# The sum over d as two row tiles of 64 rows, in two places of a ring of six PSUM banks

## The chip, the core and the metric

The kernel runs on one core of a Trainium2 chip. TensorE (PE) multiplies matrices into PSUM, which has eight banks of 512 fp32 values per partition; VectorE (DVE) and ScalarE (ACT) read PSUM; GpSimd (POOL) works on SBUF; SyncE (SP) issues most DMAs. The metric is the device time of one execution in microseconds, as the median of several runs. TensorE's granted clock is 1.2 or 2.4 GHz; the profile shows it as 0.50 or 1.00 of full speed.

## The reference

`x` has the shape (1024, 39, 16): 1024 samples, F = 39 fields, D = 16 positions d. Three layers are computed one after the other; each takes the products of the fields of `x` with the rows of the layer before:

```python
for idx, s in enumerate([128, 128, 128]):
    w = weights[idx].reshape(39, fk, s)
    out = jnp.einsum('bid,bjd,ijs->bsd', x0, xk, w) + biases[idx][None, :, None]
    outs.append(out)
    xk = out
return jnp.sum(jnp.concatenate(outs[1:], axis=1), axis=-1)
```

Only the second and the third layer go to the output, each summed over d. For the third, the sum over d is taken before the weights: with G[j, i, b] = sum over d of xk[b, j, d] * x[b, i, d], its output is the sum over i and j of w2[i, j, s] * G[j, i, b]. The sum of the second layer is the same sum with a row of ones in place of a field.

## The kernel before

The 16384 pairs (b, d) are the rows of the work. 128 rows (8 samples of 16 positions) are a batch, and 4 batches (512 rows) are a chunk; there are 32 chunks, c = 0 to 31, and 128 batches.

- **Layer 0** (`layer0`, L381) makes the first layer of a whole chunk in seven fp32 matmuls of 512 columns into the bank `o0_p`. It runs a chunk ahead. ACT then writes the high part `o0h` (`split_o0`, L255) and DVE the low part `o0l` (`split_low`, L328), both before the next chunk may start.
- **Layer 1** (`group`, L390) makes, for each batch, ten groups q = 0 to 9 of four fields (three in the last). A group is three f32r matmuls of 512 (384) columns into one PSUM bank. The groups of DVE (q = 0, 2, 4, 5, 7, 9) are multiplied and added up from PSUM by `mac_group` (L335), one instruction for each field; those of ACT (q = 1, 3, 6, 8) are scaled into SBUF by `scale_group` (L260) and added by POOL, which also adds DVE's sums and writes `o1t`, the second layer of this batch.
- **The sum over d** (`g_sum`, L414) is one fp32 matmul for each batch: the stationary operand is `o1t` (128 rows by 128), the moving one `xd`, a block-diagonal matrix of 128 rows and 8 blocks of 40 columns (39 fields and a column of ones). So 7/8 of what it streams is zero. Each fp32 matmul is two instructions on the engine here (two passes). The result of 320 columns goes to the bank `g_p`, and ACT copies it to `gs` (`copy_g`, L273).
- **Layer 2** (`layer2`, L427) multiplies `gs` by w2, 39 matmuls at three places on the way and once at the end.

All orders are written out by hand. TensorE runs through 40 slots of a chunk (ten groups of four batches); at slots 9, 13, ... 33 a `layer0` of the next chunk is put ahead of the group, and behind group 7 of a batch stands `g_sum` of the batch before it. DVE has the pairs for `layer0` at slots 0, 4, ... 24 and `split_low` at slot 37, ahead of the macs of group 7 in the last batch; ACT has `split_o0` behind group 6 of the last batch (slot 36), and `copy_g` ahead of group 8.

The groups write into a ring of `RING = 5` banks, group g = 10 b + q in bank g % 5. Before it writes, a group waits (L399 to L404) until DVE (`mac_done`) or ACT (`t_ready`) has read the group five places earlier. `g_p`, `o0_p` and `y2_p` are the other three of the eight banks.

Of the kernel before, what the change touches and what calls it, by code (L numbers as in the profile page):

```python
# [4 lines left out]
B, F, D, S = 1024, 39, 16, 128  # L5
# [3 lines left out]
HB = 512  # L9
# [13 lines left out]
NQ = -(-F // 4)  # L23
ACT_GROUPS = (1, 3, 6, 8)
DVE_GROUPS = tuple(q for q in range(NQ) if q not in ACT_GROUPS)
RING = 5
ZR = 3
POOL_OPS = 6
SLOTS = BPC * NQ
# [11 lines left out]
PE_G = 7  # L41
# [37 lines left out]
def cin_kernel(nc: bass.Bass, xr, xt, w0, b0, w1, b1, w2, b2, out):  # L79
# [4 lines left out]
    with ctx:  # L84
        def sb(name, shape, dt=f32):
            return ctx.enter_context(nc.sbuf_tensor(name, shape, dt))
# [10 lines left out]
        b1row = sb("b1row", [128, S])  # L97
        ones = sb("ones", [128, BPC])
        xn = sb("xn", [128, NB, F])
        xd = sb("xd", [128, 2, BPC, GB, FX])  # L100
        xa = sb("xa", [R3, 2, CH])
        xs = sb("xs", [R3, NT, CH])
        z = sb("z", [R3, ZR, CH])
# [11 lines left out]
        w0b = tm[0:R3, 0:2, :].rearrange("p a b -> p (a b)")[:, 0:NT * S].rearrange("p (t s) -> p t s", t=NT)  # L115

        p_p = [ctx.enter_context(nc.psum_tensor(f"p{k}", [128, HB], f32)) for k in range(RING)]
        g_p = ctx.enter_context(nc.psum_tensor("g_p", [128, HB], f32))
        o0_p = ctx.enter_context(nc.psum_tensor("o0_p", [128, CH], f32))
        y2_p = ctx.enter_context(nc.psum_tensor("y2_p", [128, HB], f32))  # L120

# [26 lines left out]
        def _(sp):  # L148
# [12 lines left out]

            def load_diagonal(c):
                if c >= 2:
                    sp.wait_ge(g_summed, (c - 1) * BPC)
                for b in range(GB):
                    sp.dma_start(xd[D * b:D * b + D, c % 2, :, b, 0:F],
                                 xt[D * b:D * b + D, c * BPC:(c + 1) * BPC, :]).then_inc(xd_in[c % 2], 16)

            def store_y1(k):
                at, n = (ENDS[k] - BATCHES[k]) * GB, BATCHES[k] * GB  # L170
                sp.wait_ge(g_ready, ENDS[k])
                sp.dma_start(out[0:S, at:at + n], gs[:, F, 0:n]).then_inc(y1_stored, 16)

            def store_y2(k):
# [17 lines left out]
            with nc.allow_non_contiguous_dma(reason="single ones, once"):  # L192
                for k in range(2):
                    for b in range(GB):
                        sp.dma_start(xd[D * b:D * b + D, k, :, b, F:FX], ones[0:D, :]).then_inc(ones_in, 16)
            load_diagonal(0)
            load_diagonal(1)
            sp.dma_start(w2s[:, :, :], w2.rearrange("(i j) s -> j i s", j=128)).then_inc(w2_in, 16)
# [16 lines left out]
        @block.gpsimd  # L215
        def _(pool):
            pool.memset(w0b, 0.0).then_inc(zeroed, 1)  # L217
            pool.memset(ones[:, :], 1.0).then_inc(ones_set, 1)
            pool.memset(xd[:, :, :, :, :], 0.0).then_inc(ones_set, 1)
            for q in (1, 3):  # L220
                low_weights(pool, q)

            for b in range(NB):
                n = b * POOL_OPS
                pool.wait_ge(t_ready, 4 * b + 2)
                pool.tensor_tensor(su[:, :], tm[:, 0, :], tm[:, 1, :], ALU.add).then_inc(pool_done, 1)  # L226
                for k in (2, 3):
                    pool.wait_ge(t_ready, 4 * b + k + 1)
                    pool.wait_ge(pool_done, n + k - 1)
                    pool.tensor_tensor(su[:, :], su[:, :], tm[:, k, :], ALU.add).then_inc(pool_done, 1)  # L230
                pool.wait_ge(pool_done, n + 3)
                pool.tensor_tensor(hs[:, :, :].rearrange("p a s -> p (a s)"), su[:, 0:2 * S], su[:, 2 * S:4 * S],  # L232
                                   ALU.add).then_inc(pool_done, 1)
                pool.wait_ge(pool_done, n + 4)
                pool.wait_ge(mac_done, (b + 1) * ND)
                pool.tensor_tensor(hs[:, :, :], hs[:, :, :], acc[:, b % 2, :, :], ALU.add).then_inc(pool_done, 1)  # L236
                pool.wait_ge(pool_done, n + 5)
                if b >= 2:
                    pool.wait_ge(g_summed, b - 1)
                pool.tensor_tensor(o1t[:, b % 2, :], hs[:, 0, :], hs[:, 1, :], ALU.add).then_inc(pool_done, 1)  # L240

        @block.scalar
        def _(act):
# [16 lines left out]
            def scale_group(b, q):  # L260

                g, k = b * NQ + q, ACT_GROUPS.index(q)
                if b:
                    act.wait_ge(pool_done, (b - 1) * POOL_OPS + max(k, 1))
                elif k == 0:
                    act.wait_ge(w0_ready, 2)
                act.wait_ge(p_ready, g + 1)
                for j, i in enumerate(fields_of(q)):
                    mul = act.activation(tm[:, k, S * j:S * j + S], p_p[g % RING][:, S * j:S * j + S], ACT.Copy,  # L269
                                         scale=xn[:, b, i:i + 1])  # L270
                mul.then_inc(t_ready, 1)

            def copy_g(b):  # L273
                k, n = batch_of(b)
                if k and n == 0:
                    act.wait_ge(y1_stored, k * 16)
                act.wait_ge(g_summed, b + 1)
                at = n * GB
                act.activation(gs[:, :, at:at + GB], g_p[:, 0:GB * FX].rearrange("p (b f) -> p f b", b=GB),  # L279
                               ACT.Copy).then_inc(g_ready, 1)  # L280

            def finish_y2(k):
                act.wait_ge(y2_summed, k + 1)
# [33 lines left out]
        def _(dve):  # L317
# [17 lines left out]
            def mac_group(b, q):  # L335
# [2 lines left out]
                dve.wait_ge(p_ready, g + 1)  # L338
                for j, i in enumerate(fields_of(q)):
                    n = DVE_FIELDS.index(i)  # L340
                    src, dst = p_p[g % RING][:, S * j:S * j + S], acc[:, b % 2, n % 2, :]
                    if n == 0 and b >= 2:
                        dve.wait_ge(pool_done, (b - 2) * POOL_OPS + 5)
                    if n == 1:
# [35 lines left out]
        def _(pe):  # L380
            def layer0(c, t):  # L381
# [3 lines left out]
                if t == 0 and c:  # L385
                    pe.wait_ge(o0l_ready, c)
                pe.matmul(o0_p[:, :], w0s[0:p, t, :], z[0:p, u % ZR, :], start=(t == 0), stop=(t == NT - 1))\  # L387
                  .then_inc(z_used, 1)

            def group(b, q):  # L390

                g, c = b * NQ + q, b // BPC
# [6 lines left out]
                if g >= RING:  # L399
                    user = g - RING  # L400
                    if user % NQ in ACT_GROUPS:
                        pe.wait_ge(t_ready, taken(user))
                    else:
                        pe.wait_ge(mac_done, macs(user))  # L404
# [3 lines left out]
                dst = p_p[g % RING][:, 0:S * len(fields_of(q))]  # L408
# [5 lines left out]
            def g_sum(b):  # L414

                c, k = b // BPC, b % BPC
                pe.wait_ge(pool_done, (b + 1) * POOL_OPS)
                if k == 0:
                    pe.wait_ge(xd_in[c % 2], (c // 2 + 1) * 16 * GB)
                if b == 0:  # L420
                    pe.wait_ge(ones_in, 2 * GB * 16)
                if b:
                    pe.wait_ge(g_ready, b)
                pe.matmul(g_p[:, 0:GB * FX], o1t[:, b % 2, :], xd[:, c % 2, k, :, :].rearrange("p b f -> p (b f)"),  # L424
                          start=True, stop=True).then_inc(g_summed, 1)

            def layer2(k, fields):  # L427

                n = BATCHES[k] * GB
                if fields[0] == 0:  # L430
                    pe.wait_ge(g_ready, ENDS[k])
# [50 lines left out]
```

## Time and profile before

| | us |
|---|---|
| Median of 3 runs (1281.54 to 1282.68) | 1282.3 |
| Profiled execution | 1280.59 |
| its span | 1278.8 |
| TensorE busy in it | 1230.5 (96%) |
| DVE busy | 981.1 (77%) |
| POOL busy | 811.9 (63%) |
| ACT busy | 659.9 (52%) |

The span runs from the first to the last instruction of the program. Busy times of TensorE come from records whose ends are modelled: a matmul's record is longer than its place in a stream of matmuls, so that the step from one start to the next tells more than the length. PEld is TensorE's weight load, which stands ahead of each matmul and overlaps the one before. The first 60 us and the last 25 us are start and end; between them the same four-batch pattern repeats 31 times, with layer 2 put in at three places.

### The profile page before, as it was taken

The page shows a single profiled execution, that of the slowest core. Times are in us where ns is not written, and L with a number is a line of the kernel's source. Part 1 is how long each engine was busy: PE and PEld are TensorE (multiplying, and loading weights), DVE is VectorE, ACT ScalarE, POOL GpSimd, SP SyncE. Part 2 cuts the span into 40 slices and gives each one's busy share as a digit, 9 for nine tenths or more (in the row PEclk, how much of TensorE's full clock was granted, in tenths as well). Part 3 has the DMA queues.
Part 4 walks back from the last instruction along what each step waited for, and adds up shares of the span by engine and source line. Part 5 has one row for each costly group of instructions (what it writes and reads, how often), then busy time and mean ns, then how long its engine had stood idle before and what let it go on. Part 6 is the DMA issues. An engine that isn't in the chain of part 4 may idle for free.

```text
span 1278.8 us, 19202 instructions
## 1 busy us (share of the span) xinstructions
PE 1230.5 (96%) x4856; PEld 911.5 (71%) x4856; DVE 981.1 (77%) x3206; ACT 659.9 (52%) x2218; POOL 811.9 (63%) x777
## 2 busy tenths in 40 slices
PE   2699999999999999999999999999999999999997
PEld 1477777777777777777777777777777777777777
DVE  2688888888887388888888887388888888887482
ACT  1455555555555255555555555255555555554361
POOL 1477666767676267666776776267766676766272
PEclk9899999999999999999999999999999999999996
DMA  9711222221111111122222111111122222210000
GB/s 217 216 38 39 59 61 61 62 61 56 45 39 47 53 51 36 53 60 61 61 61 61 49 49 38 53 54 38 39 59 61 60 62 61 56 53 21 6 1 2
DMA packets 70094, 72.19 MB, mean 56 GB/s; under 512 B 32366, under 2 KB 39903, under 8 KB 69855
## 3 DMA queue, kind: packets, MB, share of 16 engines
q1 hardware_dynamic: 63312, 67.63, 19.2%
q10 hardware_dynamic: 6671, 3.34, 1.3%
q8 instruction: 38, 0.62, 0.2%
q14 instruction: 73, 0.60, 0.2%
HBM read 69.86 MB, written 1.05 MB: 55 GB/s over the span
## 4 chain that ended last, share of the span: by engine, by line
PE 95%; DMA 2%; ACTq 1%; issue 1%; POOL 0%; ACT 0%; DVE 0%; POOLq 0%; DVEq 0%
PE p L410 23%; PE p L411 23%; PE p L412 23%; PE o_p L387 15%; PE y_p L437 6%; PE g_p L424 5%; DMA gs<-w 2%; ACTq L252 1%; ACTq L248 0%; POOL su L230 0%; ACT tm L269 0%; ACT w1h L291 0%; POOL tm L217 0%; DVE acc L349 0%; POOL hs L236 0%
## 5 line engine op out<-in xcount | busy, mean ns | idle before, releaser
L349 DVE SCALAR_TENSOR_TENSOR acc<-p,xn,acc 128x128 f32<-128x128 f32 x2688 | 740.7, 340 | 198.2 <-PE p L412 196.7
L269 ACT ACTIVATE tm<-p,xn 128x128 f32<-128x128 f32 x2048 | 584.4, 368 | 529.1 <-PE p L412 479.0
L410 PE MATMUL p<-w1h,o0h 128*128 128x512 f32 (+1 forms) x1280 | 625.9, 489 | 26.8 <-DVE o0l L331 13.8
L411 PE MATMUL p<-w1l,o0h 128*128 128x512 f32 (+1 forms) x1280 | 499.8, 390 | 0.0
L412 PE MATMUL p<-w1h,o0l 128*128 128x512 f32 (+1 forms) x1280 | 499.6, 390 | 0.0
L230 POOL TENSOR_TENSOR su<-su,tm 128x512 f32<-128x512 f32 x256 | 342.6, 1338 | 242.5 <-ACT tm L269 242.4
L410 PEld LDWEIGHTS p<-w1h,o0h 128*128 128x128 f32 x1280 | 241.4, 189 | 140.9 <-issue 63.4
L411 PEld LDWEIGHTS p<-w1l,o0h 128*128 128x128 f32 x1280 | 242.3, 189 | 99.0 <-issue 52.2
L412 PEld LDWEIGHTS p<-w1h,o0l 128*128 128x128 f32 x1280 | 241.4, 189 | 52.8
L226 POOL TENSOR_TENSOR su<-tm 128x512 f32<-128x512 f32 x128 | 185.0, 1445 | 131.5 <-ACT tm L269 131.1
L387 PE MATMUL o_p<-z,w0s 117*128 117x512 f32 (+1 forms) x448 | 230.8, 598 | 14.3 <-DVE z L326 14.3
L326 DVE TENSOR_TENSOR z<-xs,xa 117x512 f32<-117x512 f32 (+1 forms) x224 | 183.3, 819 | 3.4 <-PE o_p L387 3.4
L232 POOL TENSOR_TENSOR hs<-su 128x256 f32<-128x256 f32 x128 | 111.4, 870 | 10.0
L387 PEld LDWEIGHTS o_p<-z,w0s 117*128 117x128 f32 (+1 forms) x448 | 85.8, 192 | 38.3 <-DVE w0s L355 14.3
L236 POOL TENSOR_TENSOR hs<-hs,acc 128x256 f32<-128x256 f32 x128 | 102.8, 803 | 15.2 <-DVE acc L349 5.5
L424 PE MATMUL g_p<-xd,o1t 128*128 128x320 f32 x256 | 89.8, 432 | 4.2 <-POOL o1t L240 4.2
L437 PE MATMUL y_p<-gs,w2s 128*128 128x320 f32 (+1 forms) x312 | 84.1, 431 | 0.5 <-ACT gs L279 0.5
L279 ACT ACTIVATE gs<-g_p 128x320 f32<-128x320 f32 x128 | 56.9, 444 | 33.6 <-PE g_p L424 31.0
L437 PEld LDWEIGHTS y_p<-gs,w2s 128*128 128x128 f32 x312 | 60.8, 225 | 18.1 <-ACT gs L279 1.9
L240 POOL TENSOR_TENSOR o1t<-hs 128x128 f32<-128x128 f32 x128 | 62.6, 489 | 10.0
L424 PEld LDWEIGHTS g_p<-xd,o1t 128*128 128x128 f32 x256 | 48.2, 189 | 15.6 <-POOL o1t L240 4.6
L331 DVE SCALAR_TENSOR_TENSOR o0l<-o_p,bias,o0h 128x512 fp32r<-128x512 f32 x32 | 24.0, 751 | 38.3 <-ACT o0h L258 38.3
(17 smaller groups left out, 131.3 us busy)
## 6 DMA issues: line engine op xcount, KB each, us to landing
xs<-xr SPq DMA_DIRECT2D x640, 78.0 KB
xa<-xr SPq DMA_DIRECT2D x96, 78.0 KB
xd<-xt SPq DMA_DIRECT2D x256, 9.8 KB, 1.7
xn<-xt SPq DMA_DIRECT2D x1, 2418.0 KB, 16.4
gs<-w ACTq DMA_DIRECT2D x4, 512.0 KB, 22.9
out<-gs SPq DMA_DIRECT2D x3, 160.0 KB, 2.0
out<-y SPq DMA_DIRECT2D x3, 160.0 KB, 2.0
gs<-w ACTq DMA_DIRECT2D x1, 448.0 KB, 23.8
```

The lines of the kernel that those rows point to most:

```text
L226: pool.tensor_tensor(su[:, :], tm[:, 0, :], tm[:, 1, :], ALU.add).then_inc(pool_done, 1)
L230: pool.tensor_tensor(su[:, :], su[:, :], tm[:, k, :], ALU.add).then_inc(pool_done, 1)
L232: pool.tensor_tensor(hs[:, :, :].rearrange("p a s -> p (a s)"), su[:, 0:2 * S], su[:, 2 * S:4 * S], ALU.add).then_inc(pool_done, 1)
L269: mul = act.activation(tm[:, k, S * j:S * j + S], p_p[g % RING][:, S * j:S * j + S], ACT.Copy, scale=xn[:, b, i:i + 1])
L326: dve.tensor_tensor(z[0:p, u % ZR, :], xs[0:p, t, :], xa[0:p, c % 2, :], ALU.mult).then_inc(z_ready, 1)
L349: dve.scalar_tensor_tensor(out=dst, in0=src, scalar=xn[:, b, i:i + 1], in1=dst if n else b1row[:, :], op0=ALU.mult, op1=ALU.add)\
L387: pe.matmul(o0_p[:, :], w0s[0:p, t, :], z[0:p, u % ZR, :], start=(t == 0), stop=(t == NT - 1))\
L410: pe.matmul(dst, high, wh, start=True, stop=False)
L411: pe.matmul(dst, high, wl, start=False, stop=False)
L412: pe.matmul(dst, low, wh, start=False, stop=True).then_inc(p_ready, 1)
L424: pe.matmul(g_p[:, 0:GB * FX], o1t[:, b % 2, :], xd[:, c % 2, k, :, :].rearrange("p b f -> p (b f)"), start=True, stop=True).then_inc(g_su ...
L437: mm = pe.matmul(y2_p[:, 0:n], w2s[:, i, :], gs[:, i, 0:n], start=(i == 0), stop=(i == F - 1))
```

## The change

`g_sum` becomes two matmuls for each batch. Half h = 0, 1 takes rows 64 h to 64 h + 63 of `o1t` and of `xd` (four samples each), so it needs only 4 blocks, 160 columns: `xd` has half the columns, and the blocks of both halves share them (`b % GH`). A matmul on 64 rows is placed on a 64 by 128 tile of the array, the second at row 64; all other matmuls of the program use the 128 by 128 array as before. The two results go to two banks, and ACT copies each with an instruction of its own.

The bank `g_p` joins the ring: six banks, and twelve items in a batch instead of ten: groups 0 to 7, the two halves, groups 8 and 9. Item k uses bank k % 6 and waits for the reader of item k - 6. In terms of groups (a prime marks the batch before; g0 and g1 are the halves), each waits for the reader of:

| item | q0 | q1 | q2 | q3 | q4 | q5 | q6 | q7 | g0 | g1 | q8 | q9 |
|---|---|---|---|---|---|---|---|---|---|---|---|---|
| before | q5' | q6' | q7' | q8' | q9' | q0 | q1 | q2 | g' | - | q3 | q4 |
| after | q6' | q7' | g0' | g1' | q8' | q9' | q0 | q1 | q2 | q3 | q4 | q5 |

`g_summed` and `g_ready` count halves, so their waits are doubled. The number of DMAs is the same.

```diff
-RING = 5
+RING = 6
+HALVES = 2
+GH = GB // HALVES
+ITEMS = NQ + HALVES
...
+def item(b, q):
+
+    return b * ITEMS + (q if q <= PE_G else q + HALVES)
+
+
+def g_item(b, h):
+
+    return (b + 1) * ITEMS + PE_G + 1 + h
...
-        xd = sb("xd", [128, 2, BPC, GB, FX])
+        xd = sb("xd", [128, 2, BPC, GH, FX])
...
-        g_p = ctx.enter_context(nc.psum_tensor("g_p", [128, HB], f32))
...
-                    sp.dma_start(xd[D * b:D * b + D, c % 2, :, b, 0:F],
+                    sp.dma_start(xd[D * b:D * b + D, c % 2, :, b % GH, 0:F],
...
-                act.wait_ge(g_summed, b + 1)
-                at = n * GB
-                act.activation(gs[:, :, at:at + GB], g_p[:, 0:GB * FX].rearrange("p (b f) -> p f b", b=GB),
-                               ACT.Copy).then_inc(g_ready, 1)
+                for h in range(HALVES):
+                    act.wait_ge(g_summed, HALVES * b + h + 1)
+                    at = n * GB + h * GH
+                    g_p = p_p[g_item(b, h) % RING]
+                    act.activation(gs[:, :, at:at + GH], g_p[:, 0:GH * FX].rearrange("p (b f) -> p f b", b=GH),
+                                   ACT.Copy).then_inc(g_ready, 1)
...
+            def bank_free(k):
+
+                if k < RING:
+                    return
+                b, place = divmod(k - RING, ITEMS)
+                if b == NB and place <= PE_G:
+                    b, place = divmod(k - 2 * RING, ITEMS)
+                if PE_G < place <= PE_G + HALVES:
+                    if b:
+                        pe.wait_ge(g_ready, HALVES * (b - 1) + place - PE_G)
+                        return
+                    place -= RING
+                user = b * NQ + (place if place <= PE_G else place - HALVES)
+                if user % NQ in ACT_GROUPS:
+                    pe.wait_ge(t_ready, taken(user))
+                else:
+                    pe.wait_ge(mac_done, macs(user))
...
-                if b:
-                    pe.wait_ge(g_ready, b)
-                pe.matmul(g_p[:, 0:GB * FX], o1t[:, b % 2, :], xd[:, c % 2, k, :, :].rearrange("p b f -> p (b f)"),
-                          start=True, stop=True).then_inc(g_summed, 1)
+                for h in range(HALVES):
+                    bank_free(g_item(b, h))
+                for h in range(HALVES):
+                    rows = slice(h * GH * D, (h + 1) * GH * D)
+                    pe.matmul(p_p[g_item(b, h) % RING][:, 0:GH * FX], o1t[rows, b % 2, :],
+                              xd[rows, c % 2, k, :, :].rearrange("p b f -> p (b f)"),
+                              start=True, stop=True).then_inc(g_summed, 1)
```

On TensorE, at the end of a chunk, from `g_sum` in its last batch to group 1 of the next chunk (`p0` to `p5` are the ring's banks, `g_p` the bank of the sum over d; what a row waits for stands in brackets), before:

```order
L424 MATMUL g_p<-xd,o1t 128x320 [waits g_ready,pool_done]
L410 MATMUL p3<-w1h,o0h 128x512 [waits t_ready]
L411 MATMUL p3<-w1l,o0h 128x512
L412 MATMUL p3<-w1h,o0l 128x512
L410 MATMUL p4<-w1h,o0h 128x384 [waits mac_done]
L411 MATMUL p4<-w1l,o0h 128x384
L412 MATMUL p4<-w1h,o0l 128x384
L410 MATMUL p0<-w1h,o0h 128x512 [waits mac_done,o0l_ready,o0h_ready]
L411 MATMUL p0<-w1l,o0h 128x512
L412 MATMUL p0<-w1h,o0l 128x512
L410 MATMUL p1<-w1h,o0h 128x512 [waits t_ready]
```

and after:

```order
L453 MATMUL p2<-xd,o1t 128x160 [waits t_ready,mac_done,pool_done]
L453 MATMUL p3<-xd,o1t 128x160
L437 MATMUL p4<-w1h,o0h 128x512 [waits mac_done]
L438 MATMUL p4<-w1l,o0h 128x512
L439 MATMUL p4<-w1h,o0l 128x512
L437 MATMUL p5<-w1h,o0h 128x384 [waits mac_done]
L438 MATMUL p5<-w1l,o0h 128x384
L439 MATMUL p5<-w1h,o0l 128x384
L437 MATMUL p0<-w1h,o0h 128x512 [waits t_ready,o0l_ready,o0h_ready]
L438 MATMUL p0<-w1l,o0h 128x512
L439 MATMUL p0<-w1h,o0l 128x512
L437 MATMUL p1<-w1h,o0h 128x512 [waits mac_done]
```

The one matmul of 320 columns is now two of 160 in banks of the ring, and the last row, group 1 of the next chunk, waits for DVE's macs of group 7 where it waited for ACT's group 6.

On ACT, at the same place (`o0h` is the high part of layer 0, `gs` takes the sum over d), before:

```order
L269 ACTIVATE tm<-p1,xn 128x128 x3
L258 ACTIVATE o0h<-o0_p,bias 128x512 [waits z_used]
L279 ACTIVATE gs<-g_p 128x40x8 [waits g_summed]
L269 ACTIVATE tm<-p3,xn 128x128 [waits p_ready,pool_done]
L269 ACTIVATE tm<-p3,xn 128x128 x3
```

and after:

```order
L281 ACTIVATE tm<-p0,xn 128x128 x3
L270 ACTIVATE o0h<-o0_p,bias 128x512 [waits z_used]
L293 ACTIVATE gs<-p2 128x40x4 [waits g_summed]
L293 ACTIVATE gs<-p3 128x40x4 [waits g_summed]
L281 ACTIVATE tm<-p4,xn 128x128 [waits p_ready,pool_done]
L281 ACTIVATE tm<-p4,xn 128x128 x3
```

The copy is now two instructions, behind `o0h` and ahead of group 8 as before.

## Rows read from the trace of the kernel before

**Rows 1.** The page, busy time: engine, busy us (share of the span), instructions.

```profile
PE 1230.5 (96%) x4856; PEld 911.5 (71%) x4856; DVE 981.1 (77%) x3206; ACT 659.9 (52%) x2218; POOL 811.9 (63%) x777
```

**Rows 2.** The page, the chain of work that ended last, by engine and by line.

```profile
PE 95%; DMA 2%; ACTq 1%; issue 1%; POOL 0%; ACT 0%; DVE 0%; POOLq 0%; DVEq 0%
PE p L410 23%; PE p L411 23%; PE p L412 23%; PE o_p L387 15%; PE y_p L437 6%; PE g_p L424 5%; DMA gs<-w 2%; ACTq L252 1%; ACTq L248 0%; POOL su L230 0%; ACT tm L269 0%; ACT w1h L291 0%; POOL tm L217 0%; DVE acc L349 0%; POOL hs L236 0%
```

**Rows 3.** Waits: who waited for whom, us in total, times, longest us.

```profile
ACT tm L269 <- PE p L412: 479.0, 444, 9.8
...
POOL w1l L142 <- ACT w1h L291: 36.4, 2, 26.6
...
PE p L410 <- issue: 7.6, 31, 0.2
```

**Rows 4.** Groups by form: line, engine, operation, shapes, count | busy us, mean ns | idle.

```profile
L412 PE MATMUL p<-w1h,o0l 128*128 128x512 f32 x1152 | 456.3, 396 | 0.0
...
L279 ACT ACTIVATE gs<-g_p 128x320 f32<-128x320 f32 x128 | 56.9, 444 | 33.6 <-PE g_p L424 31.0
...
L287 ACT ACTIVATE y<-y_p,b2x 128x64 f32<-128x64 f32 x1 | 0.3, 315 | 17.0 <-PE y_p L437 17.0
```

**Rows 5.** Timeline of TensorE, end of a chunk: start us, us, engine, line, what.

```profile
603.45 0.39 PE L411 MATMUL p<-w1l,o0h 128*128 128x512 f32 x1
603.68 0.39 PE L412 MATMUL p<-w1h,o0l 128*128 128x512 f32 x1
603.92 0.70 PE L424 MATMUL g_p<-xd,o1t 128*128 128x320 f32 x2
...
604.69 0.39 PE L411 MATMUL p<-w1l,o0h 128*128 128x512 f32 x1
...
605.33 0.34 PE L411 MATMUL p<-w1l,o0h 128*128 128x384 f32 x1
605.50 0.34 PE L412 MATMUL p<-w1h,o0l 128*128 128x384 f32 x1
606.09 0.47 PE L410 MATMUL p<-w1h,o0h 128*128 128x512 f32 x1 [0.25 <-issue]
606.39 0.40 PE L411 MATMUL p<-w1l,o0h 128*128 128x512 f32 x1
...
606.86 0.39 PE L410 MATMUL p<-w1h,o0h 128*128 128x512 f32 x1
```

**Rows 6.** Timeline of the weight loads at the same place, groups 0 and 1.

```profile
606.06 0.19 PEld L410 LDWEIGHTS p<-w1h,o0h 128*128 128x128 f32 x1 [0.54 <-issue]
...
606.63 0.19 PEld L410 LDWEIGHTS p<-w1h,o0h 128*128 128x128 f32 x1
```

**Rows 7.** Timeline of DVE at the same place, cut behind the macs of group 7.

```profile
605.23 0.75 DVE L331 SCALAR_TENSOR_TENSOR o0l<-o_p,bias,o0h 128x512 fp32r<-128x512 f32 x1 [1.06 <-ACT o0h L258]
605.90 1.12 DVE L349 SCALAR_TENSOR_TENSOR acc<-p,xn,acc 128x128 f32<-128x128 f32 x4
```

**Rows 8.** Timeline of ACT at the same place: group 6, then `o0h`.

```profile
603.48 1.14 ACT L269 ACTIVATE tm<-p,xn 128x128 f32<-128x128 f32 x4 [0.96 <-PE p L412]
604.49 0.71 ACT L258 ACTIVATE o0h<-o_p,bias 128x512 fp32r<-128x512 f32 x1
```

**Rows 9.** Timeline of all engines, next batch: a late weight load; group 4's macs.

```profile
609.56 0.19 PEld L410 LDWEIGHTS p<-w1h,o0h 128*128 128x128 f32 x1 [0.16 <-DVE acc L349]
609.67 0.39 PE L410 MATMUL p<-w1h,o0h 128*128 128x512 f32 x1
...
611.06 1.11 DVE L349 SCALAR_TENSOR_TENSOR acc<-p,xn,acc 128x128 f32<-128x128 f32 x4
```

**Rows 10.** Timeline of TensorE at the end: the last sum, then layer 2.

```profile
1258.19 0.83 PE L424 MATMUL g_p<-xd,o1t 128*128 128x320 f32 x2 [4.23 <-POOL o1t L240]
1259.54 16.90 PE L437 MATMUL y_p<-gs,w2s 128*128 128x64 f32 x78 [0.53 <-ACT gs L279]
```

**Rows 11.** Windows of the bulk and of the end: busy us (count), PEclk, DMA, GB/s.

```profile
60.00:1253.00 1193.00, 1185.39 (x4702) 877.38 (x4701) 955.62 (x3145) 643.48 (x2179) 791.89 (x757) 1.00 0.18 49
...
1258.90:1276.50 17.60, 17.02 (x79) 16.71 (x78) 0.00 (x0) 0.46 (x2) 0.00 (x0) 0.50 0.01 2
```

More of the change, by code:

```diff
@@ L163, in load_diagonal @@
                 if c >= 2:
-                    sp.wait_ge(g_summed, (c - 1) * BPC)
+                    sp.wait_ge(g_summed, HALVES * (c - 1) * BPC)
                 for b in range(GB):
-                    sp.dma_start(xd[D * b:D * b + D, c % 2, :, b, 0:F],
+                    sp.dma_start(xd[D * b:D * b + D, c % 2, :, b % GH, 0:F],
                                  xt[D * b:D * b + D, c * BPC:(c + 1) * BPC, :]).then_inc(xd_in[c % 2], 16)
@@ L170, in store_y1 @@
                 at, n = (ENDS[k] - BATCHES[k]) * GB, BATCHES[k] * GB
-                sp.wait_ge(g_ready, ENDS[k])
+                sp.wait_ge(g_ready, HALVES * ENDS[k])
                 sp.dma_start(out[0:S, at:at + n], gs[:, F, 0:n]).then_inc(y1_stored, 16)
@@ L194, in _ @@
                     for b in range(GB):
-                        sp.dma_start(xd[D * b:D * b + D, k, :, b, F:FX], ones[0:D, :]).then_inc(ones_in, 16)
+                        sp.dma_start(xd[D * b:D * b + D, k, :, b % GH, F:FX], ones[0:D, :]).then_inc(ones_in, 16)
             load_diagonal(0)
@@ L238, in _ @@
                 if b >= 2:
-                    pool.wait_ge(g_summed, b - 1)
+                    pool.wait_ge(g_summed, HALVES * (b - 1))
                 pool.tensor_tensor(o1t[:, b % 2, :], hs[:, 0, :], hs[:, 1, :], ALU.add).then_inc(pool_done, 1)
@@ L268, in scale_group @@
                 for j, i in enumerate(fields_of(q)):
-                    mul = act.activation(tm[:, k, S * j:S * j + S], p_p[g % RING][:, S * j:S * j + S], ACT.Copy,
+                    mul = act.activation(tm[:, k, S * j:S * j + S], p_p[item(b, q) % RING][:, S * j:S * j + S], ACT.Copy,
                                          scale=xn[:, b, i:i + 1])
@@ L340, in mac_group @@
                     n = DVE_FIELDS.index(i)
-                    src, dst = p_p[g % RING][:, S * j:S * j + S], acc[:, b % 2, n % 2, :]
+                    src, dst = p_p[item(b, q) % RING][:, S * j:S * j + S], acc[:, b % 2, n % 2, :]
                     if n == 0 and b >= 2:
@@ L398, in group @@
                     pe.wait_ge(o0l_ready, c + 1)
[L399 to L404, printed above, removed]
+                bank_free(item(b, q))
                 cols = slice(b % BPC * 128, b % BPC * 128 + 128)
@@ L407, in group @@
                 fs = slice(fields_of(q)[0], fields_of(q)[-1] + 1)
-                dst = p_p[g % RING][:, 0:S * len(fields_of(q))]
+                dst = p_p[item(b, q) % RING][:, 0:S * len(fields_of(q))]
                 wh, wl = (w[:, fs, :].rearrange("p i s -> p (i s)") for w in (w1h, w1l))
@@ L430, in layer2 @@
                 if fields[0] == 0:
-                    pe.wait_ge(g_ready, ENDS[k])
+                    pe.wait_ge(g_ready, HALVES * ENDS[k])
                     if k == 0:
```

## The prediction

> **What bounds the kernel now.** I read the page's busy times first: TensorE is busy 96% of the span, DVE 77%, ACT 52% [rows 1]. The chain of work says the same: 95% of what ended last is TensorE, and the sum over d holds 5% of it [rows 2]. Then the waits: inside the steady part TensorE shows idle time at one kind of place only, 31 times 0.25 us [rows 3], once at each of the 31 chunk boundaries. So a microsecond taken from TensorE is a microsecond of the kernel, except around those boundaries, where something else ends last. The sum is therefore made for two places apart: a `g_sum` in the stream, and the chunk boundary.
>
> **What a `g_sum` costs now.** In a stream, f32r matmuls of 512 columns start 0.235 us apart (603.45 to 603.68 to 603.92). From L412 of group 7 to L411 of group 8 two such steps would take 0.47; with `g_sum` between them they take 604.69 - 603.68 = 1.01 [rows 5]. So `g_sum` costs 0.54 us, two passes of 0.27, 128 times. Nothing is lost in going from f32r to fp32 and back, since 0.27 is what 320 columns at two cycles of 2.4 GHz take, and the clock is 1.00 throughout [rows 11].
>
> **What the chunk boundary costs now.** From L412 of group 9 to L411 of group 0 the step is 606.39 - 605.50 = 0.89 us; unbroken it would be 0.17 + 0.235 = 0.41 [rows 5]. TensorE thus loses 0.48 us there. It waits for `o0l`, which DVE ends at 605.23 + 0.75 = 605.98, 0.08 ahead of the weight load at 606.06 [rows 6, 7]; DVE in turn waited for `o0h` of ACT, which stands behind ACT's group 6 [rows 8]. None of that chain hangs on `g_sum`, which comes behind group 6.
>
> **The two tiles: streaming.** The four passes of 160 columns take 0.135 us each by the same rate. One after another they are 0.54, as now: no gain. All side by side in pairs they are 0.27: gain 0.27. But each matmul issues both its passes before the other tile's matmul comes, so at best the second pass of tile 0 lies beside the first of tile 1: three times 0.135 = 0.405. The loads bind a little more: the 78 short passes at the end take 16.90 / 78 = 0.217 us each at 1.2 GHz, though 64 columns stream in half of that [rows 10, 11], so I read 0.217 as the load's own pace, 0.108 at 2.4 GHz; four loads are 0.433. Value taken: gain 0.11, ends 0 and 0.27.
>
> **The two tiles: the change of tile.** Every matmul of the program before uses the whole array, so no row shows a matmul on 64 rows between two on 128. Two such changes now stand in each batch, one in and one out. From below: 0, if the array takes the other tile without a pause, as it takes fp32 behind f32r. From above: the array must be empty first, and the new weights are loaded only then. Emptying is at most what a record has beyond its step, 0.396 - 0.235 = 0.16 us [rows 4, 5]; an uncovered load is 0.11, the time from a late load to its matmul [rows 9]. That makes 0.27 for a change, 0.54 for a batch. I take the emptying without the load, 2 x 0.16 = 0.32, as the next weights are loaded beside the running matmul everywhere in this trace. A batch then pays x = 0.32 - 0.11 = +0.21 us; the ends are x = -0.27 and x = +0.54.
>
> The Trainium skill, "TensorEngine Tiling (Array Packing)", section Key Properties, says that changing the tiling mode, not just the tile, drains TensorE; by that rule the value 0 for the change of tile falls away. No row of this trace can show it.
>
> **Where x counts.** Of the 128 sums, 31 lie between group 7 and the wait for `o0l` at a chunk boundary; there TensorE has 0.48 us to spare, which takes up any x up to 0.48 and gives nothing back for a negative x. The other 97 count in full: 97 x 0.21 = +20.4 us.
>
> **The ring.** Four groups of a batch now wait for a later reader than before: q0, q1, q8, q9. At the chunk boundary q1 must wait for the macs of q7, which stand behind `split_low` on DVE and end at 605.90 + 1.12 = 607.02 [rows 7], whereas its weight load starts at 606.63 [rows 6]. With 0.08 us from release to load, as for `o0l`, and 0.11 from a late load to its matmul [rows 9], the matmul starts at 607.21 instead of 606.86 [rows 5]: 0.35 us, 31 times, +10.9 us. DVE's time there comes from ACT and not from TensorE, so x changes neither this nor the start of q0. Behind the waiting matmul is the whole stream of TensorE, and nothing later gives it back: DVE goes on meanwhile, but it was not what the next groups waited for. q0 waits for q6, scaled by 604.62 [rows 8], long before 606.06. q8 of the batch after needs the macs of q4, which end at 612.17; on pace its matmul would come at 609.67 + 3 x 0.705 + 0.54 = 612.33 and its load a step of 0.235 ahead, 0.08 too early [rows 5, 9], but by then TensorE is 0.35 later. The groups q2 to q7 wait for an earlier reader than now and cost nothing.
>
> **Edits taken at nothing, with their cover.** ACT's second copy: one of 320 values takes 0.444, one of 64 0.315 [rows 4], so two of 160 take some 0.72, +0.28 a batch; it is covered by ACT's 479 us of waiting for TensorE [rows 3], and without this cover it would be 36 us. At the very end it is not covered: +0.3 us. The two halves wait for q2 and q3 of the same batch, five and four groups back, where the ring of five now lets a group follow its reader by five. Halving `xd` shortens one memset of POOL at the start, behind which POOL waits 36.4 us for ACT anyway [rows 3]. SP issues the same DMAs, released by the same sums.
>
> **The sum.** Against the profiled execution, 1280.6: +20.4 + 10.9 + 0.3 = +31.6, 1312.2. The median of the runs is 1.7 above that execution, so **1314 us**.
>
> **The rivals.**
> - *Emptied array and uncovered loads, tiles in series*: x = +0.54. 97 x 0.54 = 52.4, at the boundaries 31 x (0.54 - 0.48) = 1.9, ring and end 11.2: +65.5, 1348. For it: a load into another tile may have to wait as the matmul does. Against: loads run ahead everywhere now.
> - *No pause, tiles in series, or a pause that the overlap just pays*: x = 0, only the ring is left, +11.2, 1293.
> - *No pause, one pair of passes overlapping*: x = -0.11, 97 x -0.11 = -10.7 against +11.2: 1283, no change. The ring has eaten the gain.
> - *The other side, faster*: the two tiles run wholly beside each other, loads too, and the change of tile is free: x = -0.27, 97 x -0.27 = -26.2 + 11.2 = -15, 1267. Its place is the four passes in each `g_sum`; it turns to a gain from x = -0.115 on. Against it: the issue order of the passes, and the load's pace in [rows 10]. The same page of the Trainium skill, section Theoretical Speedup, gives up to 2x for a contraction of 64; this rival is what that rule would make of `g_sum`.
> - *The change doesn't do what it says*: the halves run as plain matmuls of half the rows. That is x = 0 again, counted there.
>
> **How the numbers follow.** Forecast (x from about 0.05 to 0.4, 1298 to 1332) 0.45; uncovered loads 0.20; only the ring 0.13; one pair and the ring eating it 0.11; faster 0.11. About 0.2%, 2.6 us, is what a measurement can tell from no change. Faster 0.11, within 0.2% 0.11, slower 0.78. The range reaches from the fourth case to the second, 1281 to 1348, and leaves out the faster one and what lies above full exposure.
>
> **What would show it.** In the profile after: the step from L439 of group 7 to L438 of group 8 gives x + 1.01 (1.22 forecast; under 1.01 the tiles overlap with no pause, near 1.55 all is uncovered). The weight load of the halves should start behind the end of group 7's matmul, not beside it, if loads wait too. The load of q1 at a chunk boundary should name DVE's macs as its releaser, 31 times some 0.4 us, and the wait of q0 should have shrunk by x. What would make it wrong: a change of tile that costs well under 0.1 us, or one that stalls longer than the emptying and the load that this trace shows.

## The result, and the profile after

The changed kernel takes **1305.1 us** (median of 4 runs, 1302.4 to 1306.1) against 1281.9 before: 23.2 us slower, ratio 1.018 with a 95% interval of 1.016 to 1.020. The forecast was 1314, slower, in a range of 1281 to 1348. The direction, the places where time is lost and the ring's wait came as worked out. The two terms that make x, what the overlap gains and what a change of tile costs, were both wrong, in mechanism and in size, and in opposite directions.

The page of the changed kernel, its busy times and the chain of work that ended last, by engine and by line (before: [rows 1, 2]):

```profile
PE 1258.2 (96%) x5112; PEld 893.4 (68%) x5112; DVE 969.1 (74%) x3206; ACT 669.2 (51%) x2346; POOL 805.9 (62%) x777
...
PE 87%; ACT 4%; DVE 4%; issue 2%; DMA 2%; ACTq 1%; POOL 0%; POOLq 0%; DVEq 0%
PE p L437 22%; PE p L438 20%; PE p L439 20%; PE o_p L401 14%; PE y_p L467 6%; PE p L453 4%; DVE acc L363 3%; ACT tm L281 3%; DMA gs<-w 2%; ACT o0h L270 1%; ACTq L264 1%; DVE z L340 0%; ACTq L260 0%; POOL su L242 0%; DVE o0l L345 0%
```

TensorE has 27.7 us more of busy records and the same share. What is new is in the chain: TensorE fell from 95% to 87%, and ACT, DVE and "issue" came in. The sum over d itself (L453) has a smaller share than before, 4% for 5%, which fits a shorter streaming.

The timeline of TensorE in the changed kernel around one sum, here the one behind group 7 in a chunk's third batch (start us, us, engine, line, what):

```profile
624.92 0.40 PE L438 MATMUL p<-w1l,o0h 128*128 128x512 f32 x1
625.16 0.40 PE L439 MATMUL p<-w1h,o0l 128*128 128x512 f32 x1
625.49 0.54 PE L453 MATMUL p<-xd,o1t 64*128 64x160 f32 x4
625.96 0.50 PE L437 MATMUL p<-w1h,o0h 128*128 128x512 f32 x1
626.30 0.40 PE L438 MATMUL p<-w1l,o0h 128*128 128x512 f32 x1
```

and the weight loads of the same stretch:

```profile
624.93 0.19 PEld L439 LDWEIGHTS p<-w1h,o0l 128*128 128x128 f32 x1
625.49 0.30 PEld L453 LDWEIGHTS p<-xd,o1t 64*128 64x128 f32 x4 [0.37 <-issue]
625.96 0.19 PEld L437 LDWEIGHTS p<-w1h,o0h 128*128 128x128 f32 x1 [0.17 <-DVE acc L363]
626.07 0.19 PEld L438 LDWEIGHTS p<-w1l,o0h 128*128 128x128 f32 x1
```

The step from L439 of group 7 to L438 of group 8 is 626.30 - 625.16 = 1.14 us; before it was 1.01 [rows 5]. So x = +0.13, the same to 0.01 in nearly all sums of the trace. How it comes about can be read off. L439's columns are in at 625.16 + 0.235 = 625.395, but the first load of the halves comes only at 625.49. The trace shows these 0.09 us as a gap, and I read them as the time in which the array empties. The load is not covered, since a load on the whole array starts beside the matmul before it (L439's at 624.93, with L438's matmul at 624.92). From 625.60 on the four passes take 0.27 together, to 625.87. Then the same again: 0.09 until the load of group 8 at 625.96, and 0.11 until its first matmul streams (the load of the second is at 626.07). That is 0.09 + 0.11 + 0.27 + 0.09 + 0.11 = 0.67 in place of 0.54. The load of group 8 names DVE as its releaser here, but that is not what holds it: in the ring of five (the tiles alone, below), where group 8 waits for ACT and not for DVE, it is as late and names no engine.

The chunk boundary in the changed kernel, TensorE (before: [rows 5]):

```profile
618.95 0.33 PE L439 MATMUL p<-w1h,o0l 128*128 128x384 f32 x1
619.39 0.47 PE L437 MATMUL p<-w1h,o0h 128*128 128x512 f32 x1
619.70 0.39 PE L438 MATMUL p<-w1l,o0h 128*128 128x512 f32 x1
619.93 0.40 PE L439 MATMUL p<-w1h,o0l 128*128 128x512 f32 x1
620.38 0.50 PE L437 MATMUL p<-w1h,o0h 128*128 128x512 f32 x1
620.71 0.40 PE L438 MATMUL p<-w1l,o0h 128*128 128x512 f32 x1
```

the weight load of group 1 there, and DVE (before: [rows 6, 7]):

```profile
620.37 0.19 PEld L437 LDWEIGHTS p<-w1h,o0h 128*128 128x128 f32 x1 [0.48 <-DVE acc L363]
```

```profile
618.53 0.75 DVE L345 SCALAR_TENSOR_TENSOR o0l<-o_p,bias,o0h 128x512 fp32r<-128x512 f32 x1 [1.06 <-ACT o0h L270]
619.20 1.12 DVE L363 SCALAR_TENSOR_TENSOR acc<-p,xn,acc 128x128 f32<-128x128 f32 x4
```

Group 0 starts 619.70 - 618.95 = 0.75 behind L439 of group 9, where it was 0.89: the boundary has taken up the 0.13 of its sum. Group 1 is late: from L439 of group 0 to L438 of group 1 the step is 620.71 - 619.93 = 0.78 instead of 0.47. Its load starts at 620.37, 0.05 behind the macs of group 7 (619.20 + 1.12), and names DVE as its releaser. A chunk is 36.72 us long in this trace, between layer 2's places, and was 36.00: 0.72 = 3 x 0.13 + 0.31 and rounding, and 31 x 0.72 = 22.3 of the 23.2 us.

### The profile page after: what moved, and what is told of

It is laid out like the page before. It is cut to its first block, busy times and chain, and to the rows that moved or that the text cites. A ratio compares the mean times of both kernels' runs of the same rounds, so it can differ in the third digit from the quotient of the medians.

```text
span 1304.3 us, 19874 instructions
## 1 busy us (share of the span) xinstructions
PE 1258.2 (96%) x5112; PEld 893.4 (68%) x5112; DVE 969.1 (74%) x3206; ACT 669.2 (51%) x2346; POOL 805.9 (62%) x777
## 4 chain that ended last, share of the span: by engine, by line
PE 87%; ACT 4%; DVE 4%; issue 2%; DMA 2%; ACTq 1%; POOL 0%; POOLq 0%; DVEq 0%
PE p L437 22%; PE p L438 20%; PE p L439 20%; PE o_p L401 14%; PE y_p L467 6%; PE p L453 4%; DVE acc L363 3%; ACT tm L281 3%; DMA gs<-w 2%; ACT o0h L270 1%; ACTq L264 1%; DVE z L340 0%; ACTq L260 0%; POOL su L242 0%; DVE o0l L345 0%
## 5 line engine op out<-in xcount | busy, mean ns | idle before, releaser
L437 PE MATMUL p<-w1h,o0h 128*128 128x512 f32 (+1 forms) x1280 | 612.5, 479 | 25.3 <-DVE o0l L345 12.0
L242 POOL TENSOR_TENSOR su<-su,tm 128x512 f32<-128x512 f32 x256 | 348.1, 1360 | 267.4 <-ACT tm L281 267.4
L438 PE MATMUL p<-w1l,o0h 128*128 128x512 f32 (+1 forms) x1280 | 501.7, 392 | 0.0
L439 PE MATMUL p<-w1h,o0l 128*128 128x512 f32 (+1 forms) x1280 | 500.3, 391 | 0.0
L438 PEld LDWEIGHTS p<-w1l,o0h 128*128 128x128 f32 x1280 | 243.2, 190 | 89.1 <-issue 52.5
L439 PEld LDWEIGHTS p<-w1h,o0l 128*128 128x128 f32 x1280 | 241.9, 189 | 52.4
L238 POOL TENSOR_TENSOR su<-tm 128x512 f32<-128x512 f32 x128 | 176.0, 1375 | 137.1 <-ACT tm L281 136.9
L340 DVE TENSOR_TENSOR z<-xs,xa 117x512 f32<-117x512 f32 (+1 forms) x224 | 165.8, 741 | 2.9 <-PE o_p L401 2.9
L244 POOL TENSOR_TENSOR hs<-su 128x256 f32<-128x256 f32 x128 | 104.3, 815 | 10.0
L293 ACT ACTIVATE gs<-p 128x160 f32<-128x160 f32 x256 | 64.7, 310 | 28.9 <-PE p L453 28.9
L252 POOL TENSOR_TENSOR o1t<-hs 128x128 f32<-128x128 f32 x128 | 69.1, 540 | 10.0
L453 PE MATMUL p<-xd,o1t 64*128 64x160 f32 x512 | 69.8, 350 | 4.2 <-POOL o1t L252 4.2
L453 PEld LDWEIGHTS p<-xd,o1t 64*128 64x128 f32 x512 | 38.7, 185 | 51.0 <-issue 33.3
```

The costliest lines, as they stand in the source:

```text
L340: dve.tensor_tensor(z[0:p, u % ZR, :], xs[0:p, t, :], xa[0:p, c % 2, :], ALU.mult).then_inc(z_ready, 1)
L439: pe.matmul(dst, low, wh, start=False, stop=True).then_inc(p_ready, 1)
L453: pe.matmul(p_p[g_item(b, h) % RING][:, 0:GH * FX], o1t[rows, b % 2, :], xd[rows, c % 2, k, :, :].rearrange("p b f -> p (b f)"), start=Tru ...
```

## The experiments

All runs are compared with the kernel before on the same chip. Where several theories make a sum, the length of a chunk in the trace is given too, from the first matmul of one to that of the next.

**The ring alone.** The ring, its twelve places and its waits stay; the sum is one matmul again, and `xd` has its eight blocks.

```diff
-                for h in range(HALVES):
-                    rows = slice(h * GH * D, (h + 1) * GH * D)
-                    pe.matmul(p_p[g_item(b, h) % RING][:, 0:GH * FX], o1t[rows, b % 2, :],
-                              xd[rows, c % 2, k, :, :].rearrange("p b f -> p (b f)"),
-                              start=True, stop=True).then_inc(g_summed, 1)
+                pe.matmul(p_p[g_item(b, 0) % RING][:, 0:GB * FX], o1t[:, b % 2, :],
+                          xd[:, c % 2, k, :, :].rearrange("p b f -> p (b f)"),
+                          start=True, stop=True).then_inc(g_summed, 1)
```

> The ring of six and its twelve places as in the change, but the sum over d stays one matmul of 320 columns on the whole array, in the first of its two places. Theory: the ring alone delays group 1 at each of the 31 chunk boundaries by 0.31 us (the step from L-low-high of group 0 to L-high-low of group 1 0.78 instead of 0.47), and nothing shrinks elsewhere, so 31 x 0.31 = +9.7 us over the kernel before, 1291 to 1293; a sum in the stream stays at a step of 1.00. Rival: the whole +23 us is the two tiles, and the ring costs nothing, as DVE's delay is taken up later in the chunk: within 2 us of before, 1280 to 1284.

Measured: 1291.9, ratio 1.0082 (1.0067 to 1.0097), as expected. Its timeline of TensorE at a chunk boundary:

```profile
574.17 0.34 PE L438 MATMUL p<-w1h,o0l 128*128 128x384 f32 x1
574.75 0.47 PE L436 MATMUL p<-w1h,o0h 128*128 128x512 f32 x1 [0.25 <-issue]
575.06 0.40 PE L437 MATMUL p<-w1l,o0h 128*128 128x512 f32 x1
575.30 0.40 PE L438 MATMUL p<-w1h,o0l 128*128 128x512 f32 x1
575.74 0.51 PE L436 MATMUL p<-w1h,o0h 128*128 128x512 f32 x1
576.08 0.39 PE L437 MATMUL p<-w1l,o0h 128*128 128x512 f32 x1
```

Group 0 waits as before (575.06 - 574.17 = 0.89), group 1 is 0.31 late (576.08 - 575.30 = 0.78). A chunk is 36.33: 31 x 0.33 = 10.2 us. So the ring alone makes the kernel slower, and the rival that it costs nothing has fallen.

**The tiles alone**, in the ring of five. The halves go to `g_p` and to columns of `y2_p`'s bank that layer 2 leaves free.

```diff
+        g_at = (g_p[:, 0:GH * FX], y2_p[:, YB:YB + GH * FX])
...
+                if b in ENDS:
+                    pe.wait_ge(y2_ready, ENDS.index(b) + 1)
+                for h in range(HALVES):
+                    rows = slice(h * GH * D, (h + 1) * GH * D)
+                    pe.matmul(g_at[h], o1t[rows, b % 2, :], xd[rows, c % 2, k, :, :].rearrange("p b f -> p (b f)"),
+                              start=True, stop=True).then_inc(g_summed, 1)
```

> The two tiles as in the change, but the ring of five banks of the kernel before; the halves go to g_p and to the free columns of y2_p's bank. Theory: a sum costs 0.13 us more than on the whole array (0.27 saved by the overlap, 0.40 paid for two changes of tile), in 97 places that count: 97 x 0.13 = +12.6 us over the kernel before, 1294 to 1296 (three waits of some 0.6 us for layer 2's bank in it or on top); the step of group 1 at the chunk boundary is 0.47 again. Rival: the tiles cost nothing in this ring, since the loss was the ring's throughout: 1281 to 1284.

Measured: 1297.9, ratio 1.0131 (1.0114 to 1.0148), 17.7 us over the kernel before, 3 more than expected. As the halves have two names here, the passes show apart in the timeline of TensorE:

```profile
584.82 0.40 PE L416 MATMUL p<-w1h,o0l 128*128 128x512 f32 x1
585.14 0.40 PE L432 MATMUL g_p<-xd,o1t 64*128 64x160 f32 x1
585.15 0.40 PE L432 MATMUL y_p<-xd,o1t 64*128 64x160 f32 x1
585.38 0.30 PE L432 MATMUL g_p<-xd,o1t 64*128 64x160 f32 x1
585.39 0.30 PE L432 MATMUL y_p<-xd,o1t 64*128 64x160 f32 x1
585.62 0.50 PE L414 MATMUL p<-w1h,o0h 128*128 128x512 f32 x1
585.95 0.40 PE L415 MATMUL p<-w1l,o0h 128*128 128x512 f32 x1
```

The weight load of group 8 behind it:

```profile
585.61 0.19 PEld L414 LDWEIGHTS p<-w1h,o0h 128*128 128x128 f32 x1 [0.17 <-issue]
```

Both first passes start 0.01 us apart, and so do both second ones: the tiles run wholly side by side. The step over the sum is 1.13 again, and the load of group 8 is again 0.09 behind the last columns (585.39 + 0.134 = 585.52). A chunk is 36.54, 0.54 longer than before; 3 x 0.13 = 0.39 is the sums, and the rest is a new wait of group 5 in a chunk's first batch (0.60 for 0.47). It was followed up, below.

**Both halves on one tile.** The second half takes rows 0 to 63 too, so rows 64 to 127 are left out of the sum, and only the time is read.

```diff
-                    rows = slice(h * GH * D, (h + 1) * GH * D)
+                    rows = slice(0, GH * D)
```

> The changed kernel, but both halves take rows 0 to 63, so both stand on the same tile of the array (the second half of the sum is not computed). Theory: the two tiles run wholly side by side in the change, so on one tile the four passes of 0.133 us come one after another: a sum costs 0.27 us more, the step over it 1.40 instead of 1.13, and the kernel 97 x 0.27 = 26 us plus at the boundaries 31 x (0.13 + 0.27 - 0.48 < 0) = 0, so 1331. Rival: the tiles already run one after another and the change of tile is cheaper than thought: no change against the changed kernel, 1303 to 1308.

Measured: 1349.5, ratio 1.0537 (1.0521 to 1.0552): 44 us over the changed kernel where 26 was expected. The step over a sum is 1.40 to 1.41 as worked out, but not in a chunk's first batch (timeline of TensorE):

```profile
606.87 0.40 PE L439 MATMUL p<-w1h,o0l 128*128 128x512 f32 x1
607.20 0.81 PE L453 MATMUL p<-xd,o1t 64*128 64x160 f32 x4
608.74 0.50 PE L437 MATMUL p<-w1h,o0h 128*128 128x512 f32 x1 [0.74 <-DVE acc L363]
609.08 0.39 PE L438 MATMUL p<-w1l,o0h 128*128 128x512 f32 x1
```

There it is 609.08 - 606.87 = 2.21: the four passes take 0.81 instead of 0.54, and then group 8 stands 0.8 us more for DVE's macs of group 4. So the overlap is worth 0.27 a sum, as the theory had it, and the rival (no overlap) has fallen; but a wait of 31 x 0.8 = 25 us came with it that the theory did not have.

**The halves apart.** The second half is issued behind group 8: four changes of tile in a batch, and no overlap.

```diff
-                    if q == PE_G and b:
-                        g_sum(b - 1)
+                    if q in (PE_G, PE_G + 1) and b:
+                        g_sum(b - 1, (q - PE_G,))
```

> The changed kernel, but the second half is issued behind group 8 instead of right behind the first: two more changes of tile in each batch, and no overlap of the halves. Theory: each half then costs two changes (0.40) and two passes (0.27), 0.66, where both together cost 0.66; so +0.66 in each of the 97 batches that count, 64 us, and at the 31 boundaries 0.66 less the 0.34 us of waiting that is left there, 10 us: 1379. Rival: the change of tile costs nothing by itself and the 0.13 us are the shorter matmuls' own: then the halves apart cost 2 x 0.33, no more than together apart from the overlap: 97 x 0.27 = 26, 1331.

Measured: 1432.5, ratio 1.118 (1.1163 to 1.1197), 53 us above the theory and 101 above the rival. Each half costs 0.66 at its place, as expected, where the rival had 0.33. But the trace again shows group 8 of a chunk's first batch waiting for DVE, and longer (waits of TensorE, us in total, times, longest; the one of 6.8 us stands at the start of the program, in the changed kernel too):

```profile
PE p L437 <- DVE acc L363: 45.9, 32, 6.8
```

**Sums in pairs.** To share the two changes of tile, the sums of two batches are made together, in the second and the fourth batch of a chunk; ring of five, banks as in the tiles alone. `o1t` gets four buffers instead of two, and layer 2 comes in six parts instead of four.

```diff
-BATCHES = (40, 40, 40, 8)
+BATCHES = (23, 24, 24, 24, 24, 9)
...
-                    if q == PE_G and b:
-                        g_sum(b - 1)
+                    if q == PE_G and b % 2:
+                        g_sum(max(b - 2, 0), min(b, PAIR))
```

> Tiles with the price of a change of tile shared: the sums of two batches are made together, behind group 7 of every second batch (the second and the fourth of a chunk), four matmuls between one change in and one out; ring of five banks of the kernel before; results in g_p and in y2_p's bank, for which layer 2 is done in six parts instead of four. Theory: a pair costs two changes (0.40) and two overlapped pairs of passes (0.53), 0.93 against 2 x 0.535 = 1.07 on the whole array. The one in the fourth batch ends ahead of the wait for the low part of layer 0: 0.39 more than the single sum there now, within the 0.48 us that TensorE waits, so free. The other counts: 0.93 in place of three sums of 0.535. So 31 x (1.61 - 0.93) = -21 us against the kernel before, some 1261; by the same working with sums that don't overlap it would be 31 x (1.61 - 1.47) = -4 less the overrun at the boundary, 31 x 0.45, slower by 10: 1291.

Measured: 1309.9, ratio 1.0248 (1.0229 to 1.0267): 49 us off the theory, and nearer to the rival for another reason. A pair costs what it should (the step over it is 1.41, 0.94 more than 0.47), and at the boundary group 0 waits only 0.06 (a step of 0.47 instead of 0.41). But DVE now holds TensorE up elsewhere (waits of TensorE, us in total, times, longest; the kernel before has neither line for more than one time):

```profile
PE p L418 <- DVE acc L357: 20.2, 56, 8.3
PE p L418 <- ACT tm L274: 15.7, 5, 4.1
```

DVE and POOL at the chunk's start show why (timelines of DVE and of POOL):

```profile
585.13 1.21 DVE L334 TENSOR_TENSOR z<-xs,xa 117x512 f32<-117x512 f32 x1
...
588.34 1.75 DVE L334 TENSOR_TENSOR z<-xs,xa 117x512 f32<-117x512 f32 x1
```

```profile
584.51 1.29 POOL L235 TENSOR_TENSOR su<-su,tm 128x512 f32<-128x512 f32 x1 [1.08 <-ACT tm L274]
...
588.25 1.29 POOL L231 TENSOR_TENSOR su<-tm 128x512 f32<-128x512 f32 x1
```

The same multiply of DVE, `z`, takes 1.21 and 1.75 us here and 0.67 in other places of this trace. Both times a POOL instruction had started before it, and `z` ends 0.54 behind that one's end (584.51 + 1.29 = 585.80, 586.34; 588.25 + 1.29 = 589.54, 590.09). It is so throughout this trace: between 60 and 1240 us, 88 of the 212 multiplies take more than 0.72, and every one of them started with a POOL instruction under way and ends 0.53 to 0.57 behind it. So `z`, with two inputs from SBUF, stands still until POOL is all but done. The Trainium skill, "SBUF — State Buffer", section Who interferes with whom, says that a VectorE instruction with two SBUF inputs and a GpSimd instruction that reads SBUF share a port as an exclusive lock, whichever starts first blocking the other. These rows agree: `z` takes up to 1.80 for 0.67 where POOL was first. Besides, five copies of ACT waited 33 us in all for the stores of the second layer's sums, which SP had queued behind loads that wait for a chunk's last sum, and at four of those places TensorE's granted clock fell to 1.2 GHz after TensorE had waited 2.9 to 4.1 us for ACT.

**DVE's multiply later.** If DVE's backlog at a chunk's start and this multiply in it are the cause, moving it must take the waits away. Five kernels got this edit alone: the kernel before, the changed one, the tiles alone, both halves on one tile, and the halves apart. In the pairs, the stores were moved ahead of those loads as well, so there two edits are in one run.

```diff
-DVE_PAIRS = {4 * t: t for t in range(NT)}
+DVE_PAIRS = {4 + 4 * t: t for t in range(NT)}
```

> The kernel before with DVE's pairs for layer 0 four slots later, as the null for the other runs. Theory: TensorE in the kernel before never waits for DVE inside a chunk, only for the low part of layer 0 at its start, so nothing changes: 1278 to 1283. Rival: layer 0 now waits for its pairs, or the chunk's start is bound by DVE's backlog already: a change of more than 5 us either way.

> The changed kernel with DVE's pairs four slots later. Theory: what it lost (97 x 0.13 for the two changes of tile, 31 x 0.31 for group 1 behind the low part of layer 0 and the macs of group 7) does not hang on the pairs: 1301 to 1307, no change. Rival: DVE's backlog at the chunk's start also makes the wait of group 1, so 5 to 10 us come back: 1295 to 1300.

> Both halves on the same tile, with DVE's pairs four slots later. Theory: of the 64 us that the same tile cost, 26 were the passes one after another, and the rest a wait of 0.80 us of group 8 in the first batch of a chunk for DVE, whose multiply of two SBUF operands stood still while POOL ran; without it there 31 x 0.80 = 25 us come back: 1349 - 25 = 1324, 1320 to 1333. Rival: that wait comes with the longer sum itself: 1345 to 1352.

> The tiles in the old ring of five, with DVE's pairs four slots later. Theory: of its 16.8 us (0.54 a chunk) three times 0.13 are the sums and 0.13 a wait of group 5 in a chunk's first batch, behind a multiply of DVE that stood still beside POOL; without it 31 x 0.13 = 4 us come back: 1294, 1292 to 1296. Rival: the whole is the price of the tiles: 1296 to 1300.

> The halves apart, with DVE's pairs for layer 0 four slots later. Theory: the trace of the halves apart shows each half at a step 0.66 us longer, as worked out, and besides a wait of some 1.4 us of group 8 in the first batch of each chunk for DVE, which the later pairs take away: 1432 - 31 x 1.4 = 1389, 1382 to 1396. Rival: the wait belongs to the halves themselves: 1428 to 1434.

> The pairs of sums with two edits against what held them up: DVE makes the pairs for layer 0 four slots later (slots 4 to 28 instead of 0 to 24), so that none falls into its backlog at the chunk's start, and the stores of the second layer's sums stand ahead of the loads that wait for the last sum of a chunk. Theory: with the waits of group 5 in the first batch (0.45 us) and of group 0 in the second (0.45) gone, a chunk falls from 36.37 to about 35.4, 0.6 under the kernel before, 31 x 0.6 = 18 us: 1262, up to 1270 with the two more starts of layer 2. Rival: DVE's whole work, not the place of this multiply, limits the chunk's first batch: then the waits only move, 1295 to 1310.

| kernel, with the multiply later | us | ratio to before (95%) | without the edit |
|---|---|---|---|
| kernel before | 1279.9 | 0.9996 (0.9987 to 1.0005) | 1280.2 |
| changed kernel | 1300.5 | 1.0156 (1.0142 to 1.017) | 1305.1 |
| tiles alone, ring of five | 1293.9 | 1.0097 (1.0081 to 1.0113) | 1297.9 |
| both halves on one tile | 1327.0 | 1.0358 (1.0344 to 1.0372) | 1349.5 |
| halves apart | 1363.7 | 1.0638 (1.0619 to 1.0657) | 1432.5 |
| sums in pairs, stores earlier | **1259.4** | 0.9832 (0.9819 to 0.9846) | 1309.9 |

By itself the edit does nothing: the kernel before has 36.00 us a chunk with it and without. In the changed kernel a chunk stays at 36.72 too. Of its 4.6 us less, 1.7 are in the comparison (the kernel before took 1280.2 beside it and 1281.9 beside the changed kernel), and the second chunk begins at 80.7 us instead of 83.4 in the trace, so the rest lies at the start of the program. It stands just under the 1301 to 1307 expected, and what the change lost per chunk does not hang on the multiply. On the tiles alone the wait of group 5 is gone and with it 4 us, to the expected 1294: a chunk is 36.40 instead of 36.54. So the two parts of the change add up: 0.40 a chunk from the tiles and 0.33 from the ring alone are the 0.72 of the changed kernel. On one tile 22.5 us came back of 25 expected, and the step in a chunk's first batch is 1.41 like the others.

The halves apart came back by 69 us where 43 were expected. The waits for DVE account for 43: a chunk in which the clock stayed up took 40.02, and takes 38.63 with the multiply later. The rest is TensorE's clock: in the kernel with the waits the granted clock fell to 1.2 GHz fifteen times in the steady part, each time after TensorE had stood for DVE (such a chunk took 41.6), and with the waits gone it never did. The windows of the two kernels show it (busy us and count of PE, PEld, DVE, ACT, POOL, then the mean granted clock), halves apart:

```profile
80.00:1400.00 1320.00, 1280.32 (x4870) 884.26 (x4869) 998.80 (x3093) 642.42 (x2266) 745.42 (x743) 0.98 0.15 44
```

and with the multiply later:

```profile
80.00:1320.00 1240.00, 1238.82 (x4805) 858.46 (x4803) 966.26 (x3051) 631.34 (x2231) 737.64 (x733) 1.00 0.17 47
```

By a mean of 0.98 over 1320 us some 26 us of full clock are lost, an estimate from a rounded mean that fits the missing amount. What is left, 1363.7 against 1300.5 of the changed kernel with the same edit, is 63 us: 93 sums by another 0.66 are 61, and at the boundary the second half lay wholly in time that TensorE waits there. The theory of the halves apart had 0.34 us of waiting left there and so 10 us more; but group 1's wait took up the rest. In this trace the step to group 0 is 0.40 instead of 0.75 and the one to group 1 is 0.49 instead of 0.78, so the ring's price is gone once TensorE comes late enough by itself.

The pairs, freed of the waits, beat both kernels: 1259.4 (1262 expected), 1.7% under the kernel before and 3.4% under the changed one. The timeline of TensorE over a pair:

```profile
614.80 0.40 PE L420 MATMUL p<-w1h,o0l 128*128 128x512 f32 x1
615.13 0.40 PE L439 MATMUL g_p<-xd,o1t 64*128 64x160 f32 x1
615.13 0.40 PE L439 MATMUL y_p<-xd,o1t 64*128 64x160 f32 x1
...
615.64 0.30 PE L439 MATMUL g_p<-xd,o1t 64*128 64x160 f32 x1
615.65 0.30 PE L439 MATMUL y_p<-xd,o1t 64*128 64x160 f32 x1
615.87 0.50 PE L418 MATMUL p<-w1h,o0h 128*128 128x512 f32 x1
616.21 0.40 PE L419 MATMUL p<-w1l,o0h 128*128 128x512 f32 x1
```

616.21 - 614.80 = 1.41: two changes of tile at 0.20 and four passes of 0.134 on each of two tiles. A chunk is 35.33, 0.67 under the kernel before, and 31 x 0.67 = 20.8 us is the whole gain. Of the 50 us between the two kernels with pairs, 31 x 1.04 = 32 are in the chunks, which the later multiply gave back; the other 18 lie around layer 2's places, where the stores held ACT. No run separates the two edits; they are told apart by place, and by the waits for DVE and for the stores, which are both gone from the steady part of the later trace.

## Why the prediction was right, and where its steps were not

- **What bounds the kernel.** Right. TensorE's stream sets the time in the steady part: each of the sums' 0.13 us shows in the length of a chunk, three out of four.
- **Streaming: wrong.** The step said "each matmul issues both its passes before the other tile's matmul comes" and took a gain of 0.11, with the load's pace as a second bound. The traces show both tiles' first passes 0.01 us apart, then both second ones, and the loads of both tiles beside each other too: the gain is 0.27, the end of the range that was put aside. One tile for both halves costs those 0.27 back.
- **Change of tile: wrong in its parts, too low in its sum.** It took 2 x 0.16 for emptying the array and no load. Measured: a gap of about 0.09, read as the emptying, and 0.11 for a load that does not run beside the matmul ahead, 0.20 a change, 0.40 a batch. The forecast had ruled the load out "as the next weights are loaded beside the running matmul everywhere in this trace"; that holds within one tile size only. The Trainium skill, "TensorEngine Tiling (Array Packing)", section Key Properties, says that changing the tiling mode drains TensorE. The trace agrees, with the gap of 0.09 at each change.
- **x.** +0.21 forecast, +0.13 measured. The two errors (0.16 too little gained, 0.08 too little paid) partly cancel, which is luck: alone, the one would have put the forecast 16 us too high and the other 8 us too low. Times 97 places this makes 12.6 us instead of 20.4, most of the 9 us by which the forecast was too high.
- **Where x counts.** Right: at the 31 boundaries group 0's wait shrank by 0.14, and x there cost nothing.
- **The ring.** Right in place, releaser and count; 0.31 us instead of 0.35, 9.6 us instead of 10.9, shown by the ring alone. Release to load took 0.05 for the macs, not the 0.08 of `o0l`. That x changes nothing in this wait holds only as long as group 0 waits as well: in the halves apart, with the multiply later, it did not, and group 1's wait was nearly gone. So the first rival's 1.9 us at the boundaries were counted twice.
- **Covers.** ACT's two copies took 0.310 each instead of the 0.36 assumed, and are not waited for. The ring's other new waits, q8, q9 and q0, cost nothing in the trace.
- **The rivals.** *Faster* had the overlap right and the free change of tile wrong. *Uncovered loads* had the load right and the tiles in series wrong. *One pair overlapping* had neither part right: both pairs overlap, and there is a pause.

## What to carry to other kernels

Row tiles halved the streaming of a matmul with a block-diagonal operand here, from 0.54 to 0.27 us, but each change between tile and whole array cost 0.20 us, so a single pair of short matmuls between two long streams lost 0.13 us, while two pairs between the same two changes won 0.13. Sharing a ring of buffers moves every wait in it: list for each user whose reader it now waits for, and look for the reader that stands behind something slow. And when TensorE is moved by some tenths of a microsecond, look again at the engine that was second: here the gain of the pairs was there at once, and it showed in the time only after DVE's multiply had been moved out of its backlog and the stores ahead of the loads.

## What the runs showed of the hardware beyond what was expected

- Two matmuls on 64-row tiles at rows 0 and 64 start 0.01 us apart in both their fp32 passes, and 160 columns take 0.134 us a pass on both at once.
- A load for another tile size starts 0.09 us after the last columns of the matmul ahead, where loads on the whole array start beside it.
- DVE's multiply of two SBUF operands took 0.67 us alone and up to 1.80 where a POOL instruction had started before it, ending 0.53 to 0.57 behind that one in all 88 cases of one trace. How long it took hung on when POOL had started.
- Where TensorE stood for DVE in each chunk (the halves apart), its granted clock fell to 1.2 GHz fifteen times in the steady part, and some 26 us (an estimate from the mean clock) were lost by that on top of the waits themselves.
